# Transposing the attention probabilities one image at a time on row halves, and alternating the halves in attend

**Trace summary.** How to read it: one execution, slowest core, us unless ns; L and a number is a source line. 1 busy time by engine, 2 the same in 40 slices (tenths; PEclk the granted TensorE clock), 3 DMA queues, 4 the chain that set the end, 5 groups by cost and what they waited for, 6 DMA issues and landing times.

```text
span 117.5 us, 4228 instructions
## 1 busy us (share of the span) xinstructions
PE 113.6 (97%) x1735; PEld 106.6 (91%) x1735; DVE 84.7 (72%) x219; ACT 66.6 (57%) x147; POOL 63.5 (54%) x91
## 2 busy tenths in 40 slices
PE   6999999999999999999999999999999999999990
PEld 6999998779868899999999999999999999999990
DVE  0859879659969657888887979787967888134282
ACT  4468844786326455767676766446230149975640
POOL 5100293899053565669876989846003046998000
PEclk9999999999999999999999999999999999999999
DMA  3999999997645520000000000000000000000014
GB/s 103 314 379 389 417 425 434 415 348 149 172 112 128 134 71 0 6 6 0 6 6 0 6 0 6 6 0 8 0 6 0 0 6 0 0 0 6 3 45 162
DMA packets 3947, 12.52 MB, mean 107 GB/s; under 512 B 914, under 2 KB 1545, under 8 KB 3416
## 3 DMA queue, kind: packets, MB, share of 16 engines
q1 hardware_dynamic: 3730, 11.78, 28.5%
q10 hardware_dynamic: 198, 0.47, 1.9%
HBM read 9.21 MB, written 0.61 MB: 84 GB/s over the span
## 4 chain that ended last, share of the span: by engine, by line
PE 96%; DVE 1%; issue 0%; DVEq 0%
PE bank L994 24%; PE bank L1070 12%; PE bank L903 12%; PE bank L866 10%; PE bank L1120 8%; PE bank L1135 8%; PE bank L1049 7%; PE bank L1032 5%; PE bank L1018 5%; PE bank L911 3%; PE bank L878 2%; DVE late L846 1%; PE bank L946 1%; PE bank L1085 0%; DVE ones L591 0%
## 5 line engine op out<-in xcount | busy, mean ns | idle before, releaser
L994 PE MATMUL bank<-xn_hi,wqk_hi 128*128 128x296 f32 x64 | 20.6, 321 | 0.0
L316 POOL TENSOR_TENSOR rs<-ve,power 128x1 f32<-128x1 f32 (+1 forms) x10 | 6.0, 605 | 26.2 <-DVE ve L637 26.2
L994 PE MATMUL bank<-xn_hi,wqk_lo 128*128 128x296 f32 x64 | 19.1, 299 | 0.0
L994 PE MATMUL bank<-xn_lo,wqk_hi 128*128 128x296 f32 x64 | 19.1, 299 | 0.0
L362 POOL TENSOR_TENSOR probs<-probs,rinv 128x296 f32<-128x296 f32 x16 | 12.6, 790 | 7.5 <-DVE rinv L779 7.1
L357 POOL TENSOR_TENSOR SM<-SM,top 128x296 f32<-128x296 f32 x16 | 10.6, 682 | 5.4 <-DVE top L768 5.4
L994 PEld LDWEIGHTS bank<-xn_hi,wqk_hi 128*128 128x128 f32 x64 | 12.0, 188 | 0.8 <-DVE xn_lo L675 0.2
L333 POOL TENSOR_TENSOR wqk_lo<-wqk_sb,wqk_hi 128x512 fp32r<-128x512 f32 x8 | 10.3, 1284 | 4.3 <-ACT wqk_hi L517 4.1
L498 ACT ACTIVATE z_hi<-bank,cols 128x296 fp32r<-128x296 f32 x16 | 7.3, 506 | 8.7 <-PE bank L1049 8.6
L994 PEld LDWEIGHTS bank<-xn_lo,wqk_hi 128*128 128x128 f32 x64 | 12.1, 189 | 0.0
L731 DVE TENSOR_SCALAR qk<-bank,cols 128x296 f32<-128x296 f32 x16 | 8.0, 502 | 5.6 <-PE bank L994 5.5
(11 more groups left out here) (93 smaller groups left out, 321.0 us busy)
## 6 DMA issues: line engine op xcount, KB each, us to landing
xw_sb<-in_xw SPq DMA_DIRECT2D x6, 424.0 KB, 6.0
w_sb<-in_w SPq DMA_DIRECT2D x2, 1024.0 KB, 12.2
wqk_sb<-in_wqk SPq DMA_DIRECT2D x1, 1536.0 KB, 17.3
Vc<-Vt SPq DMA_DIRECT2D x11, 128.0 KB
wv_sb<-in_wv SPq DMA_DIRECT2D x2, 512.0 KB, 7.6
wo_sb<-in_wo SPq DMA_DIRECT2D x1, 1024.0 KB, 21.2
wqk_sb<-in_wqk SPq DMA_DIRECT2D x1, 512.0 KB, 8.3
out<-late SPq DMA_DIRECT2D x4, 128.0 KB, 1.7
```

The lines of the kernel that those rows point to most:

```text
L994: last = mm(J_BANK[half][:, 0:HALF], a[:, w], b[:, k, tok], start=(m == 0), stop=(m == len(terms) - 1))
```

**Starting point.**

| what | value |
|---|---|
| time, median of 3 runs | 119.45 us (119.37 to 119.95) |
| the profiled execution's own time | 119.26 us |
| its span | 117.5 us |
| TensorE matmul busy (PE) | 113.6 us, 97% |
| VectorE (DVE), ScalarE (ACT), GpSimd (POOL) busy | 84.7, 66.6, 63.5 us |
| granted TensorE clock | 9 of 9 tenths in all 40 slices of the span |

**Computes.**

```python
h = concat([cls, patches @ W.T + b]) + pos_embed
n = layernorm(h)
q, k, v = n @ W_Q + b_Q, n @ W_K + b_K, n @ W_V + b_V          # 16 heads
a = softmax(where(tril, q @ k.T / 8, -1e5))                    # 37 x 37 per image and head
z = einsum('bpih,biqp->bqih', v, a)
h = h + W_O @ z + b_O
h = h + relu(layernorm(h) @ q(W1).T + b1) @ q(W2).T + b2       # q: weights rounded to -1, 0, 1
```

**Change tried.** The probabilities were transposed four blocks per head, each block 101 x 101 with both image sides in it, into one PSUM bank per head. Now each block of each side is transposed by itself: 37 rows of partitions 0 to 36 or 64 to 100, 101 wide (two images of it), the sides in turn, each side into a bank of its own. Both banks are whole only after the last transposes, and ScalarE copies a side at a time. In attend the loops over head and side are exchanged. The store of the last output tile is issued by ScalarE's queue in place of SyncE's.

```diff
-            for i, (t, n) in enumerate(TILES):
+            for i, (t, n) in enumerate(TILES[:NT - 1]):
                 sp.wait_ge(y_ready, i + 1)
                 sp.dma_start(out[t:t + n, :], y[0:n, i, :]).then_inc(stored, 16)
             sp.wait_ge(stored, 16 * NT)
...
-            def transposed(j, h):
+            def transposed(j, side):
 
-                act.wait_ge(t_done, 2 * j + h + 1)
-                act.activation(PT[0:ROWS, h, :].rearrange("p (b k) -> p b k", b=BLOCKS), blocks(T_BANK[h][0:ROWS, :]),
+                act.wait_ge(t_done, 2 * j + side + 1)
+                act.activation(PT[0:ROWS, :, :].rearrange("p h (k s q) -> p (h k) s q", k=4, s=2)[:, :, side, :],
+                               T_BANK[side][0:ROWS, 0:BLOCKS * SEQ].rearrange("p (b q) -> p b q", b=BLOCKS),
                                ACT.Copy).then_inc(pt_ready, 1)
...
+            t, n = TILES[NT - 1]
+            act.wait_ge(y_ready, NT)
+            act.dma_start(out[t:t + n, :], y[0:n, NT - 1, :]).then_inc(stored, 16)
...
             def probs_transposed(j):
+                if j:
+                    pe.wait_ge(pt_ready, 2 * j)
+                else:
+                    pe.wait_ge(v_ready, 2 * NT)
                 for h in range(2):
                     pe.wait_ge(p_ready, 2 * j + h + 1)
-                    if j:
-                        pe.wait_ge(pt_ready, 2 * j - 1 + h)
-                    else:
-                        pe.wait_ge(v_ready, 2 * NT)
                     for k in range(4):
-                        c = slice(128 * k, 128 * k + ROWS)
-                        last = nc.tensor.transpose(T_BANK[h][0:ROWS, c], P[j % 2][h][0:ROWS, c], ident[0:ROWS, 0:ROWS])
-                    last.then_inc(t_done, 1)
+                        c = slice((4 * h + k) * SEQ, (4 * h + k + 1) * SEQ)
+                        for side in range(2):
+                            of = slice(64 * side, 64 * side + SEQ)
+                            last = nc.tensor.transpose(T_BANK[side][0:ROWS, c], P[j % 2][h][of, 128 * k:128 * k + ROWS],
+                                                       ident[of, of])
+                            if h and k == 3:
+                                last.then_inc(t_done, 1)
...
                 for b in range(BLOCKS):
                     c = slice(b * SEQ, (b + 1) * SEQ)
-                    for part in range(2):
-                        at = slice(64 * part, 64 * part + SEQ)
-                        for h in range(2):
-                            d = j * 128 + 64 * h
+                    for h in range(2):
+                        d = j * 128 + 64 * h
+                        for part in range(2):
+                            at = slice(64 * part, 64 * part + SEQ)
                             last = mm(Z_BANK[part][64 * h:64 * h + 64, c], Vc[at, b, d:d + 64], PT[at, h, c],
                                       start=True, stop=True)
-                        if b == BLOCKS - 1:
-                            last.then_inc(z_done[part], 1)
+                            if b == BLOCKS - 1 and h:
+                                last.then_inc(z_done[part], 1)
```

More of the change, by code:

```diff
@@ L551, in _ @@
                         queries(j + 1, c)
-                for h in range(2):
+                for side in range(2):
                     if j >= 1:
-                        transposed(j - 1, h)
+                        transposed(j - 1, side)
                 for h in range(2):
```

**After the run.** New time over old: 1.0178, so slower.

The changed kernel takes 121.86 us (median of 4 runs, 121.48 to 122.12) against 119.70 us before in the same comparison: a ratio of 1.0178, 95% interval 1.0145 to 1.0212. It is 2.2 us slower, where 2.9 us less had been forecast. The profiled execution has a span of 120.1 us.

What follows compares the result with a forecast made beforehand. TensorE was taken to bound the kernel, with 96% of the chain: 8 x (0.30 transposes + 0.12 attend) = 3.4 us saved, about 0.5 lost to the softmax wait, store perhaps 0.1 sooner; about 2.9 remain: 116.6 us, range 115.2 to 118.9.

Steps and rivals of the forecast that it cites:

- TensorE bounds the stage, so its time per pair decides: Attention stage: TensorE holds 96% of the chain of waits, so its time on transposes and attend counts, eight times.
- A transpose costs 0.80 ns per moving column, so sixteen of 37 columns take 0.24 to 0.47 us: Transposes of the probabilities: 0.18 to 0.41 us saved per pair against 0.65 us, taken as 0.30.
- The overlap of the two halves: Sixteen short transposes: 0.24 us per pair if the two row halves fully overlap, 0.47 us one after the other.
- The slower way: Transposes: all sixteen take 81 ns each for loading 101 weight columns, 5.2 us more, 124.6 us; chance of slower 0.12.
- The way in and out at nothing: Around each pair's transposes: the forecast's sum had no term for going to row halves and back.
- Attend gains 0.12 us per pair by alternating row halves: Attend's 64 records: the new loop order alternates row halves as the scores do, saving 0 to 0.19 us, taken as 0.12.
- 0.5 us given back to the softmax wait of the next-to-last pair: Next-to-last pair's transposes already wait for the softmax; TensorE's gain within the last two periods is lost there, about 0.5 us.
- The copies into PT have room: Two PT copies on ScalarE start together, but 12 passes lie between them and attend; no time was charged.
- the last store is 0.1 us sooner: End of the kernel: the last output store leaves its queue perhaps 0.1 us sooner.

**Why the prediction was wrong.**

The forecast was 116.6 us (115.2 to 118.9); the kernel takes 121.86 us, against 119.70 before.

**Main cause.** The kernel is slower because each set of short transposes pays 0.26 us more for going from passes over all 128 rows to transposes on row halves and back, and because nothing is gained against that: the sixteen short transposes take as long as the eight long ones. With the transposes and the copies behind them put back and the rest of the change kept, the kernel took 119.61 us, ratio to before 0.9989 (0.9964 to 1.0014), so nothing else in the change costs or gains more than 0.3 us.

- *The sixteen short transposes take as long as the eight long ones.* A slot, from one start to the next, is 89 ns in both kernels: one transpose of 101 x 101 before, two on the two row halves side by side after. From first to last start it is 0.62 us before and 0.65 us after. The cut in moving columns from 101 to 37 is lost, since the data to be transposed is the stationary operand (the weights, loaded ahead of each transpose), and its 101 columns are loaded for a short transpose as for a long one.
- *Going to row halves and back costs 0.26 us per pair.* The trace shows it as gaps between starts: 225 ns in place of 135 from the last pass to the first transpose, 184 in place of 31 from the last transpose to the next pass, 242 in place of 221 from that pass to the one behind it. With three passes put between the two heads' transposes, so that the way in and out is paid twice in six pairs, the changed kernel took 124.06 us, 2.2 us more; the same split in the kernel before gave 119.76 us, ratio 1.0013 (0.9982 to 1.0043).

Together the stretch from the last pass ahead to the second pass behind is 0.29 us longer in seven of eight pairs: 2.0 us of the 2.2 measured. In the profiled execution pauses of 0.30 and 0.14 us in two sets of scores add to it. The cause of the pauses is open: of the kernels traced, the three with sixteen transposes in one place pause at the same set of scores (0.30, 0.30 and 0.79 us), and the five others don't.

**Point by point.**

- *TensorE bounds the stage, so its time per pair decides:* right. It had 96% of the chain before and after, and grew from 113.6 to 116.2 us busy.
- *A transpose costs 0.80 ns per moving column, so sixteen of 37 columns take 0.24 to 0.47 us:* this is the step that failed. The price came from eight transposes with 101 moving and 101 weight columns, which can't tell the one from the other (their 0.65 us makes 81 ns each; their starts are 89 ns apart). It was put on the side that the change cuts. The runs show that the other side sets it: when the sixteen took 128 weight columns instead of 101, with 37 moving as ever, their weight loads fell from 166 to 139 ns, the slot from 89 to 62 ns, and the time to 120.24 us. The overlap of the two halves, the other part of this step, did come: pairs start 2 to 4 ns apart.
- *The slower way, each short transpose paying its load of 101 columns:* the cause was named, but its price, 5.2 us, took the sixteen one after the other. Side by side they come out even.
- *The way in and out at nothing:* this is the second step that failed; the sum had no term for it, and the runs show 0.26 us per pair. Yet the trace before held it: from the last pass to attend, also on row halves, it is 0.22 us, and the two passes behind the scores start 0.24 us apart, where passes follow each other by 0.14 us.

```profile
44.91 0.29 PE L994 MATMUL bank<-xn_hi,wqk_lo 128*128 128x296 f32 x1
45.13 1.14 PE L1049 MATMUL bank<-PT,Vc 37*64 37x37 f32 x64
46.09 0.85 PE L1018 MATMUL bank<-qk 64*37 64x37 f32 x64
46.86 0.40 PE L994 MATMUL bank<-xn_hi,wqk_hi 128*128 128x296 f32 x1
47.10 0.30 PE L994 MATMUL bank<-xn_lo,wqk_hi 128*128 128x296 f32 x1
```

- *Attend gains 0.12 us per pair by alternating row halves:* wrong. It takes 0.95 us in the new order and 0.96 in the old. The prediction had named a reason that fits, weights of 64 columns against the scores' 37; no run varied that width.
- *0.5 us given back to the softmax wait of the next-to-last pair:* there was no gain to lose. The excess there shrank instead: from first to last transpose this pair took 235 ns more than the others before, in part for that wait, and 19 after. The mechanism is right: when the weights were widened to 128 columns and the transposes did get shorter, this pair alone gained nothing, with one step of 0.30 us before its second head.
- *The copies into PT have room; the last store is 0.1 us sooner:* the first holds, the second as far as one trace of each kernel can show 0.08 us. Attend follows the last pass by 0.22 us in both kernels. From the end of the last addition on VectorE to the end of the span it is 2.24 us after (117.86 to 120.1) and 2.32 us before (115.18 to 117.5).

The Trainium skill bears on both causes. Its page "TensorE: Matmul & The Clock Gate", section "LDWEIGHTS (loading the stationary operand)", has the time of a weight load go with its columns, at columns / 1.2 in ns, whatever the rows; as an estimate 101 columns are 84 ns, and the trace agrees with slots of 89 ns on 37 and on 101 rows. For 128 columns the same estimate is 107 ns, and there the runs differ: slots of 62 ns on 37 rows and 87 on 101. Its page "TensorEngine Tiling (Array Packing)", section "Key Properties", says that a change of tiling mode drains the engine; the trace fits that, with 225 and 184 ns where the full-row transposes show 135 and 31.

**Left open.** The width of the weights and the number of PSUM rows that a transpose writes changed together, so no run parts the two. Why attend takes longer than the scores, and what makes the pauses in the scores, was not tested. Only one pair shows transposes beside other work on row halves: the next-to-last, where they stand directly behind the scores. There the way in was no longer than before (127 ns in both kernels, as from scores to a pass), but the way out was (184 ns in place of 31).

**What to carry to other kernels.**

A price per column read from a square shape fits the moving and the stationary side alike; before cutting one of them, find a line of the trace where the two differ. A transpose that cuts only the moving side saves nothing while the weight load sets the slot. Small work on row halves between passes over all rows pays a way in and out each time (0.26 us here), so it has to save more than that each time.

**What the hardware showed that was not expected.**

- A weight load of exactly 128 columns was shorter than one of 101: 140 against 169 ns per record, on 101 rows, and 139 against 166 on 37. Padding the transposes from 101 to 128 columns took the changed kernel from ratio 1.0178 to 1.0035. The Trainium skill, on the page "TensorE: Matmul & The Clock Gate", section "Weight-path perf modes — Fast Weight Load (FWL) and DoubleRow", has a fast load at 128 weights, but not for FP32; these operands are float32, and the measurement decides. Whether it is that same load no run shows.
- Where the weights are 128 wide, the slot goes with the moving columns, or with the rows, of which there are as many in a transpose. The kernel before has such transposes of xn, two each time, on 128 and on 80 rows:

```profile
24.57 0.38 PE L878 MATMUL bank<-ident,xn 128*128 128x128 f32 x2
...
25.26 0.30 PE L878 MATMUL bank<-ident,xn 80*128 80x80 f32 x2
```

  These start 108 ns apart with 128 moving columns and 73 ns with 80; with 101 it was 87 ns in the kernel before with its weights widened. So for the 101 x 101 transposes of the kernel before, cutting the time of the weight load alone saved 2 ns of 89.
- Transposes written four of one side, then four of the other, still ran side by side: they started in pairs, 13 to 28 ns apart, and the last transposes of the two sides reported their end 59 ns apart, where in sequence it would be some 0.18 us.
